# A startup with unread TensorE products, an identity made on GpSimd, W1 in five parts, and other slots for gathers and layer 0

**Trace summary.** The page is one execution under the profiler, slowest core; times in us unless marked ns, Lnnn a source line. Parts: engine busy times, 40 slices in busy tenths (PEclk is TensorE's granted clock), DMA queues, the critical chain, the costliest instruction groups (busy, mean ns, idle before and its releaser), DMA issues.

```text
span 679.8 us, 11247 instructions
## 1 busy us (share of the span) xinstructions
PE 656.3 (97%) x3042; PEld 521.8 (77%) x3042; DVE 555.5 (82%) x1557; ACT 441.2 (65%) x1449; POOL 466.0 (69%) x372
## 2 busy tenths in 40 slices
PE   4889999999999999999999999999999999999997
PEld 3667677777778777777778877877778877777877
DVE  3547899999994599999995589999997489999870
ACT  3454577687763677777773477778775377777851
POOL 6886588888884488888885268787886377444440
PEclk9978999999999999999999899999999999999999
DMA  6022472240403103121221300304040300400000
GB/s 219 8 64 72 125 240 82 55 127 6 124 11 93 39 4 107 27 83 52 72 63 32 95 8 22 113 18 116 18 118 12 106 17 10 120 3 5 1 1 1
DMA packets 38707, 42.30 MB, mean 62 GB/s; under 512 B 18174, under 2 KB 22899, under 8 KB 38516
## 3 DMA queue, kind: packets, MB, share of 16 engines
q1 hardware_dynamic: 32661, 40.23, 19.5%
q0 software_dynamic: 5632, 1.31, 1.9%
q10 hardware_dynamic: 351, 0.05, 0.1%
HBM read 8.89 MB, written 0.00 MB: 13 GB/s over the span
## 4 chain that ended last, share of the span: by engine, by line
PE 69%; DVE 2%; ACT 1%; issue 0%; DVEq 0%
PE p_u L797 16%; PE p_u L799 15%; PE p_u L798 15%; PE p_tower L820 5%; PE p_x L772 4%; PE p_g L811 4%; PE p_x L767 1%; PE p_x L766 1%; PE p_x L769 1%; PE p_tower L847 1%; DVE parts L630 1%; PE p_tower L833 1%; PE p_tower L832 1%; PE p_tower L839 1%; DVE z L589 1%; PE p_tower L840 0%
## 5 line engine op out<-in xcount | busy, mean ns | idle before, releaser
L445 ACT ACTIVATE prod<-p_u,x0t 128x128 f32<-128x128 f32 x1024 | 290.3, 375 | 108.1 <-PE p_u L799 90.5
L630 DVE SCALAR_TENSOR_TENSOR parts<-p_u,x0t,parts 128x128 f32<-128x128 f32 x1024 | 283.3, 340 | 52.0 <-PE p_u L799 43.8
L797 PE MATMUL p_u<-w1h,x1h 128*128 128x512 f32 (+1 forms) x640 | 290.2, 453 | 1.0 <-ACT x1h L426 0.8
L799 PE MATMUL p_u<-w1h,x1l 128*128 128x512 f32 (+1 forms) x640 | 251.7, 393 | 0.0
L798 PE MATMUL p_u<-w1l,x1h 128*128 128x512 f32 (+1 forms) x640 | 251.6, 393 | 0.0
L331 POOL DMA_INDIRECT emb<-table_in,idx_all x176 | 206.2, 1172 | 51.0 <-issue 47.7
L350 POOL TENSOR_TENSOR parts<-parts,prod 128x512 f32<-128x512 f32 x128 | 176.3, 1377 | 63.7 <-ACT prod L445 50.9
L797 PEld LDWEIGHTS p_u<-w1h,x1h 128*128 128x128 f32 x640 | 121.7, 190 | 39.0 <-issue 8.2
L798 PEld LDWEIGHTS p_u<-w1l,x1h 128*128 128x128 f32 x640 | 122.5, 191 | 35.8 <-issue 10.8
L799 PEld LDWEIGHTS p_u<-w1h,x1l 128*128 128x128 f32 x640 | 121.7, 190 | 26.4
L345 POOL TENSOR_TENSOR parts<-prod 128x512 f32<-128x512 f32 x64 | 83.3, 1302 | 77.1 <-ACT prod L445 71.8
(11 more groups left out here) (79 smaller groups left out, 383.3 us busy)
## 6 DMA issues: line engine op xcount, KB each, us to landing
fac_b<-xx SPq DMA_DIRECT2D x90, 234.0 KB
fac_a<-xx SPq DMA_DIRECT2D x45, 78.0 KB
emb<-table_in,idx_all POOLq DMA_INDIRECT x176, 3.8
g_all<-w_in SPq DMA_DIRECT2D x3, 832.0 KB, 8.0
w<-w_in SPq DMA_DIRECT2D x1, 2496.0 KB, 10.0
xx<-xx SPq DMA_DIRECT2D x30, 78.0 KB
fac_b<-xx SPq DMA_DIRECT2D x15, 156.0 KB
bd<-x0t SPq DMA_DIRECT2D x120, 10.0 KB
```

The costliest lines, as they stand in the source:

```text
L445: last = nc.scalar.activation(dst[:, i * H:(i + 1) * H], u[:, i * H:(i + 1) * H], ACT.Copy, scale=x0t[:, par, t, j:j + 1])
L630: nc.vector.scalar_tensor_tensor(out=chain[i][:, p], in0=u[:, i * H:(i + 1) * H], scalar=x0t[:, par, t, j:j + 1], in1=add, op0=ALU.mult, o ...
L797: nc.tensor.matmul(u, xh, wh, start=True, stop=False)
L799: nc.tensor.matmul(u, xl, wh, start=False, stop=True).then_inc(u_full, 1)
```

**Starting point.**

| | before |
|---|---|
| median of 3 runs | 683.77 us (680.81 to 684.93) |
| profiled execution, own time | 681.6 us |
| its span | 679.8 us |
| busy PE / PEld | 656.3 / 521.8 us |
| busy VectorE (DVE) | 555.5 us |
| busy ScalarE (ACT) / GpSimd (POOL) | 441.2 / 466.0 us |
| mean granted TensorE clock | 0.987 |

**Reference program.**

```python
e = jnp.stack([tbl_f[ids[:, f]] for f in range(39)], axis=1)      # (512, 39, 16)
def _cin_layer(X0, Xi, W, b):
    Wr = W.reshape(H, F0_, Fi)
    return jnp.einsum('hjk,bjd,bkd->bhd', Wr, X0, Xi) + b[None, :, None]
Xi = X0
for W, b in Ws:                                                    # W0 (128, 39*39), W1 and W2 (128, 39*128)
    Xi = _cin_layer(X0, Xi, W, b)
    res.append(Xi.sum(axis=2))
z = jnp.concatenate(res, axis=1)
h = jnp.concatenate([z, dense_ctx], axis=1)
h = jnp.maximum(h @ W_top1 + b_top1, 0.0)
h = jnp.maximum(h @ W_top2 + b_top2, 0.0)
y = h @ W_top3
```

**Patch.** Fourteen fp32 products of 192 columns over a block of ones, which nothing reads, run on TensorE before the first gathered rows are there. `eye` and `rep` are made by GpSimd (memset and affine_select) and no longer loaded by six transfers. W1 comes in five parts of 7 and 4 x 8 slices for three of 13; ScalarE and VectorE halve the first two before the slots and the others in slots 1 to 6 of tile 0. GpSimd issues 14 gathers ahead of its first addition (3 of group 1), the other 8 of group 1 after the additions of tile 0, and has other quotas after that. Layer 0 of group 1 moves from slots 30 to 39 to slots 35 to 39, its last step is cut into the first tile and the rest, and its `fac_a` is placed from ScalarE's queue; layer 0 of group 2 moves to slots 13 to 35 and is no longer split in halves, nor are the halves of W0 made before group 1. The buffer of the first layer-0 products (`first_z0`) moves out of `z0`.

```diff
-REP_COLS = XX_ROWS
-F_X0, F_X0_OUT, F_PICK, F_PICK_OUT, F_XT_OUT, F_LAYER0, F_X1 = 0, 1, 3, 4, 5, 7, 7
+REP_COLS = 4 * F
+F_X0, F_X0_OUT, F_PICK, F_PICK_OUT, F_XT_OUT, F_LAYER0, F_X1 = 1, 2, 3, 4, 5, 7, 7
 F_G = 8
-F_S_COLUMNS = 30
-F_S_PAIR = [30 + k for k in range(GROUPS)]
-F_S_ADD = [32 + k for k in range(GROUPS)]
-F_S_X1, F_S_X1L, F_S_Z1 = 38, 39, 31
-F_S_W0 = 16
-GATHER_ORDER = [(M, g) for M in range(2, MACROS * BLOCKS) for g in range(GATHERS)]
-GATHER_QUOTA = [6, 5, 3, 4] + [3] * 4 + [3, 3, 3, 2] * (MACROS * BLOCKS - 2)
-S_COLUMNS = 2
-S_PAIR = [1 + 9 * k // 2 for k in range(GROUPS)]
-S_HIGH = [s + 1 for s in S_PAIR]
-S_LOW = [s + 3 for s in S_PAIR]
-S_ADD = [s + 6 for s in S_PAIR]
+F_S_Z1 = 29
+WARM_UPS = 14
+AHEAD = 3
+GATHER_ORDER = [(M, g) for M in range(1, MACROS * BLOCKS) for g in range(GATHERS)][AHEAD:]
+GATHER_QUOTA = [8, 2, 9, 4, 5, 4, 4, 4, 4, 3, 3, 2] + [3, 3, 3, 2] * (MACROS * BLOCKS - 3)
+W1_PARTS = [(32, 39), (24, 32), (16, 24), (8, 16), (0, 8)]
+W1_SLOT_HIGH = [None, None, 1, 3, 5]
+W1_SLOT_LOW = [None, None, 2, 4, 6]
+S_W0_HIGH, S_W0_LOW = 5, 7
+S_COLUMNS = {1: 35, 2: 13, 3: 2}
+F_S_FAC_A = 33
+S_PAIR = {1: [35, 36, 36, 37, 37, 38, 38], 2: [15 + 3 * k for k in range(GROUPS)],
+          3: [1 + 9 * k // 2 for k in range(GROUPS)]}
+S_ADD = {1: [36, 37, 37, 38, 38, 39, 39], 2: [s + 2 for s in S_PAIR[2]], 3: [s + 6 for s in S_PAIR[3]]}
+S_HIGH = [s + 1 for s in S_PAIR[3]]
+S_LOW = [s + 3 for s in S_PAIR[3]]
+S_X1 = {M: S_ADD[M][-1] for M in (1, 2, 3)}
+S_X1L = {M: min(S_X1[M] + 1, 39) for M in (1, 2, 3)}
+SPLIT_FROM = 3
...
+        top = sb("top", [128, C1 + C2 + 2, BLOCK_B])
+        h1, h2 = top[:, 0:C1, :], top[:, C1:C1 + C2, :]
+        z2, z3 = top[:, C1 + C2, :], top[:, C1 + C2 + 1, :]
+        first_z0 = top[0:ROWS, 0:GROUPS, :]
...
-                for i in range(STACK):
-                    row = -GROUPS * i % F
-                    sp.dma_start(fac_a[i * F:(i + 1) * F, par, :], xx[row:row + F, par, :]).then_inc(a_in[par], 16)
-                if M == 1:
+                if M > 1:
+                    for i in range(STACK):
+                        row = -GROUPS * i % F
+                        sp.dma_start(fac_a[i * F:(i + 1) * F, par, :], xx[row:row + F, par, :]).then_inc(a_in[par], 16)
+                else:
                     sp.wait_ge(w0_summed, 1)
...
-            step = F * H // W1_PARTS
-            for i in range(W1_PARTS):
-                c = slice((W1_PARTS - 1 - i) * step, (W1_PARTS - i) * step)
+            for i, (j0, j1) in enumerate(W1_PARTS):
+                c = slice(j0 * H, j1 * H)
                 sp.dma_start(w1_raw[:, c], w1_d[:, c]).then_inc(w1_in[i], 16)
...
+            nc.gpsimd.memset(eye[:], 1.0).then_inc(eye_set, 1)
+            nc.gpsimd.memset(rep[:], 1.0).then_inc(rep_set, 1)
+            pool.wait_ge(rep_set, 1)
+            nc.gpsimd.affine_select(out=rep[:], in_=rep[:], pattern=[[0, REP_COLS // F], [-1, F]],
+                                    compare_op=ALU.is_equal, fill=0.0, base=0, channel_multiplier=1).then_inc(rep_made, 1)
+            pool.wait_ge(eye_set, 1)
+            nc.gpsimd.affine_select(out=eye[:], in_=eye[:], pattern=[[-1, ROWS]],
+                                    compare_op=ALU.is_equal, fill=0.0, base=0, channel_multiplier=1).then_inc(eye_made, 1)
             pool.wait_ge(idx_made, 1)
             for t in range(TILES):
                 for g in FIRST_PARTS[t]:
                     gather(0, g, first_in[t])
-            for g in range(GATHERS):
+            for g in range(AHEAD):
...
+            def tile_x1():
+                act.wait_ge(l0_added, GROUPS)
+                act.wait_ge(z1_made, 1)
+                act.wait_ge(f_x1l_made, TILES)
+                act.wait_ge(f_x1h_made, TILES)
+                nc.scalar.activation(x1f[:, 0:128], p_x1[:, 0:128], ACT.Identity, bias=b0).then_inc(tile_x1f_made, 1)
+                act.wait_ge(tile_x1f_made, 1)
+                nc.scalar.activation(x1h[:, 1, 0:128], x1f[:, 0:128], ACT.Copy).then_inc(tile_x1h_made, 1)
+                nc.scalar.activation(x1f[:, 128:COLS], p_x1[:, 128:COLS], ACT.Identity, bias=b0).then_inc(x1f_made, 1)
+                act.wait_ge(x1f_made, 1)
+                nc.scalar.activation(x1h[:, 1, 128:COLS], x1f[:, 128:COLS], ACT.Copy).then_inc(x1h_made, 1)
...
-                        if M == 0 and s == F_S_W0:
+                        if M == 0 and s in W1_SLOT_HIGH:
+                            w1_high(W1_SLOT_HIGH.index(s))
...
+            def first_fac_a():
+                act.wait_ge(xx_in, 16 * STACK)
+                for i in range(STACK):
+                    row = -GROUPS * i % F
+                    act.dma_start(fac_a[i * F:(i + 1) * F, 1, :], xx[row:row + F, 1, :]).then_inc(a_in[1], 16)
...
-            act.wait_ge(eye_cleared, 1)
-            act.dma_start(eye[0:2 * F, 0:2 * F], eye_d).then_inc(eye_in, 16)
-            act.dma_start(eye[2 * F:ROWS, 2 * F:ROWS], eye_d[0:F, 0:F]).then_inc(eye_in, 16)
-            for at in range(0, REP_COLS, F):
-                n = min(F, REP_COLS - at)
-                act.dma_start(rep[:, at:at + n], eye_d[0:F, 0:n]).then_inc(rep_in, 16)
-            act.wait_ge(rep_in, 16 * -(-REP_COLS // F))
+            act.wait_ge(rep_made, 1)
...
             w1_high(0)
+            first_x1(0)
             w1_high(1)
-            first_x1(0)
-            w1_high(2)
...
-                if M == 1:
-                    dve.wait_ge(f_l0_full, TILES)
...
+            def tile_x1l():
+                dve.wait_ge(tile_x1h_made, 1)
+                nc.vector.tensor_tensor(out=x1l[:, 1, 0:128], in0=x1f[:, 0:128], in1=x1h[:, 1, 0:128].bitcast(FP32),
+                                        op=ALU.subtract).then_inc(tile_x1l_made, 1)
+            def rest_x1l():
+                dve.wait_ge(x1h_made, 1)
+                nc.vector.tensor_tensor(out=x1l[:, 1, 128:COLS], in0=x1f[:, 128:COLS],
+                                        in1=x1h[:, 1, 128:COLS].bitcast(FP32), op=ALU.subtract).then_inc(x1l_made, 1)
...
-                        if M == 0 and s == F_S_W0 + 2:
+                        if M == 0 and s in W1_SLOT_LOW:
+                            w1_low(W1_SLOT_LOW.index(s))
+                        if M == 1 and s == 0:
+                            rest_x1l()
+                        if M == 1 and s == S_W0_LOW:
                             dve.wait_ge(w0h_made, 1)
...
-            nc.vector.memset(eye[:], 0.0).then_inc(eye_cleared, 1)
+            nc.vector.memset(x0t[:], 1.0).then_inc(ones_set, 1)
             dve.wait_ge(idx_in, 32)
             nc.vector.tensor_tensor(out=idx_all[:], in0=row_of[:], in1=base[:], op=ALU.add).then_inc(idx_made, 1)
-            nc.vector.memset(x0t[:], 1.0).then_inc(ones_set, 1)
             nc.vector.memset(bd[:], 0.0).then_inc(bd_cleared, 1)
...
-                if k in SPLIT and M > 1:
+                if k in SPLIT and M >= SPLIT_FROM:
...
-                    pe.wait_ge(w1l_made, W1_PARTS - js[0] * W1_PARTS // F)
+                    pe.wait_ge(w1l_made, q // 2 + 1)
...
+                        if T == TILES and q == 0:
+                            pe.wait_ge(tile_x1h_made, 1)
+                            pe.wait_ge(tile_x1l_made, 1)
+                        if T == TILES + 1 and q == 0:
+                            pe.wait_ge(x1h_made, 1)
+                            pe.wait_ge(x1l_made, 1)
...
+            ones = x0t[:].rearrange("p a t j -> p (a t j)")
+            pe.wait_ge(ones_set, 1)
+            for _ in range(WARM_UPS):
+                nc.tensor.matmul(p_u[RING - 1][:, 0:192], ones[:, 0:128], ones[:, 128:320], start=True, stop=True)
+            pe.wait_ge(eye_made, 1)
+            pe.wait_ge(rep_made, 1)
```

More of the change, by code:

```diff
@@ L71 @@
 C2 = TOP2 // 128
-W1_PARTS = 3
 TILES_BLOCK = MACROS * TILES
@@ L129, in build @@
         z0 = sb("z0", [ROWS, Z_RING, COLS])
-        first_z0 = z0[:].rearrange("p r c -> p (r c)")[:, 0:GROUPS * 128].rearrange("p (k c) -> p k c", c=128)
         z0h = sb("z0h", [ROWS, HALVES_RING, COLS], FP32R)
@@ L162, in build @@
         idx_in = sem("idx_in")
-        eye_in = sem("eye_in")
+        eye_set = sem("eye_set")
+        eye_made = sem("eye_made")
         w0_in = sem("w0_in")
-        w1_in = [sem(f"w1_in{i}") for i in range(W1_PARTS)]
+        w1_in = [sem(f"w1_in{i}") for i in range(len(W1_PARTS))]
         w2_in = sem("w2_in")
@@ L172, in build @@
         first_in = [sem(f"first_in{t}") for t in range(TILES)]
-        eye_cleared = sem("eye_cleared")
-        rep_in = sem("rep_in")
+        rep_set = sem("rep_set")
+        rep_made = sem("rep_made")
         rep_a_made = sem("rep_a_made")
@@ L208, in build @@
         x1l_made = sem("x1l_made")
+        tile_x1f_made = sem("tile_x1f_made")
+        tile_x1h_made = sem("tile_x1h_made")
+        tile_x1l_made = sem("tile_x1l_made")
         z1_made = sem("z1_made")
@@ L234, in halves_free @@
                 engine.wait_ge(l0_added, GROUPS * (M - 1) + SPLIT[i - HALVES_RING] + 1)
-            elif M > 2:
```

(75 more changed lines are left out.)

6 lines of the change are left out of this document (removed).

**Predicted.** It took the 81 us startup, a chain through TensorE with long waits, as what the change acts on. Savings of 1.5 + 1.9 + 1.8 + 4 + 0.5 less 2 gave 7.7, some 10 us with less VectorE crowding: 674 us, 667 to 680.

**After the run.** Run time went up by 0.94%.

The changed kernel is slower: 689.72 us median (686.58 to 691.24, 12 runs) against 683.32 us (679.18 to 686.60, 12 runs), a ratio of 1.0094 (95% interval 1.0066 to 1.0121). On a second occasion it took 692.61 us beside 683.56 us, ratio 1.0154 (1.0070 to 1.0238). Ratios leave out the runs that took over 1.5% more than the fastest of their kernel, medians and ranges count all. The profiled execution took 686.12 us, its span 684.2 us; it is the fastest of all, so its early part flatters the change.

What follows compares the result with a forecast made beforehand.

Steps and rivals of the forecast that it cites:

- 7.7 us saved ahead of group 1's first slot: Startup up to group 1's first slot: savings of 1.5, 1.9, 1.8, 4 and 0.5 us, less 2 us added.
- 2.3 us more for less crowding on VectorE: VectorE: a little for less crowding, raising the sum from 7.7 to some 10 us.
- the work per slot from group 1's first slot on is nearly the same: Group 1's first slot onward, 599 of 680 us: nearly unchanged work; the change acts on the 81 us before.
- 1 us, the dearer additions: Group 2's layer 0: four unsplit additions of about 1.05 us each, estimated to add 1 us in all.
- 1.5 us in tile 0's layer 0: Tile 0's layer 0 on TensorE: 3.33 us falls to 1.83 if unread products have already raised the clock.
- 1.9 us ahead of it: TensorE between 10 and 15 us: busy 4.20 us, 1.9 us less at the same pace ratio.
- 1.8 us behind it: First quads: nine 384-column products at 0.42 us instead of 0.69 save about 1.8 us.
- 4 us for the gap before tile 1: The 3.0 us wait and slow stretches behind it: shorter waits and earlier GpSimd additions save 4 us.
- the turnover to group 1: Step into group 1: waits 0.82 us; a first step of one tile should give 0.5 us back.
- The way to a slower kernel that I named: GpSimd's identity delays gathers 3 us, group 1's layer 0 is late at slot 35, TensorE slows: 688 us; slower 0.04.

**Why the prediction was wrong.**

I forecast 674 us, 667 to 680, faster by 1.4%; it is slower by 0.9% (689.7 us for 683.3), and on a second occasion by 1.5% (692.6 for 683.6). The sum was 7.7 us saved ahead of group 1's first slot, and 2.3 us more for less crowding on VectorE, which came from no row and which no run shows. (A group is 32 samples in four tiles of ten slots; in its 40 slots the next group's layer 0 is prepared from gathered rows.)

**The step that failed first: that the work per slot from group 1's first slot on is nearly the same, and that the change acts on the startup alone.** Group 1's 40 slots took 35.3 us before and 41.7 and 43.7 us in two traces of the changed kernel, and 39.0 to 44.2 us in every kernel that had group 2's layer 0 in its new slots and unsplit. I priced that part of the change at 1 us, the dearer additions; the later slots and the new order of gathers I priced at nothing.

**The main cause, shown by putting it back.** With gathers, slots and halves of layer 0 as before and only the startup changed, the kernel took 683.9 us (678.7 to 695.6; ratio 0.999, 0.995 to 1.004), the whole change beside it 692.6 us (689.9 to 694.2; ratio 1.015, 1.007 to 1.024); group 1 fell from 43.7 to 35.8 us. So about 9 us, by the ratios 11, are lost through the new schedule for gathers and layer 0 of the next groups. In the changed kernel's first trace the 6.4 us of group 1 are 3.2 us in which TensorE had no work, mostly waits for a VectorE product two slots ahead of it in program order, about 1.7 us through a granted clock of 0.96 in place of 1.00 behind these waits, and 1.5 us of dearer work. In the second trace TensorE had no work for 5.2 us. 3.7 us of that are one wait: VectorE got TensorE's signal 1.9 us after the recorded end of the matmul, and the product stood behind the additions that needed it.

**Which part of the schedule is settled only in part, and from one trace each.** With the gathers alone put back, group 1 still took 39.0 us for 35.8 with the slots and halves back as well: slots and unsplit additions cost about 3.2 us; that kernel's times, 683 to 702 us, settle nothing. With the additions moved to six slots behind their products the waits for products went to nothing and the clock stayed at 1.00. Group 1 took 39.6 us all the same: 1.5 us more work, so the 1 us for the unsplit additions was nearly right, and 1.9 us of waiting for group 2's input, because the last addition had moved to the last slot. Moving group 1's layer 0 back to its old slots, alone or with that, left the kernel at 691 to 694 us. What the unsplit additions cost in the old slots was not tried. Longer runs of gathers, put into the kernel with the changed startup alone, raised groups 1 and 2 from 71.2 to 76.6 us by making VectorE's products longer where GpSimd's additions run beside them, and the time to 692.9 us (ratio 1.013, 1.004 to 1.022). In the changed kernel's own first trace the products were not longer on average (0.80 us against 0.81), though the one behind its longest wait was (1.24 us); so that collision is not the bulk of what it lost there. Nor are late rows: VectorE waited for no rows in group 1 in either trace of it. What the new gathers add to the 3.2 us, by which way, stays open.

**The second failed step: 7.7 us from the startup.** I expected the unread products to bring TensorE to its faster pace for good, 1.5 us in tile 0's layer 0, 1.9 us ahead of it and 1.8 us behind it (by its own numbers, nine times 0.27 us, the last is 2.4). In the first trace most of that is there: tile 0's layer 0 took 1.80 us for 3.33, the first slot started 4.3 us earlier, tile 3 7.9 us earlier. But that execution was the earliest of those that I have traces of. In the second trace of the same kernel the granted clock was 1.00 from 5.0 to 11.5 us, under the unread products and the first rows, and 0.50 from 11.6 to 21.7 us: layer 0 took 3.33 us again. In the nine traces of kernels with the unread products the clock came up under them at 4.4 to 7.0 us; it was down to half again by 11.2 to 13.6 us in seven, and by 17.1 and 17.3 us in the two in which it had come up last (6.8 and 7.0 us). Only in these two layer 0 took 1.80 us. So that gain hung on when the clock came up, which differs here between two traces of one kernel (6.8 and 4.7 us). In the eight of them besides the first, layer 0 took 3.3 us five times, the first slot started at 17.7 to 20.8 us, against 19.8 before, and group 1 at 81.3 to 91.0 us, against 81.0. In all eight one of the first two kinds of matmul ran at the lower pace (0.66 us for 384 columns or 0.80 us for 512), and in the first trace the 512-column one did. The startup alone took 683.9 us for 683.6 before; the change without the unread products took 691.8 us, with them 692.6. The waits that I counted as gone (4 us for the gap before tile 1) came back in other places: a wait of 2.2 us before tile 2 in the first trace, of 3.7 us in the second. The gap of 3.0 us before tile 1 stood, in the trace of before, behind a signal of TensorE that came 4.0 us after the recorded end of its matmul, and I had taken it for work that the change moves.

**The third: that what is won ahead of group 1 stays won.** I gave the turnover to group 1 0.5 us back; tile 3, whose last five slots now hold all of group 1's layer 0, took 21.5 us for 15.7 in the first trace. When the placing of group 1's gathered rows (`fac_a`) alone was moved five slots earlier, tile 3 fell to 16.0 us and group 1 rose to 44.2 us, and the time stayed at 691.8 us. I did not follow GpSimd's stream either: with nine gathers of group 2 placed behind tile 2's additions, the last of them ends at 71 to 84 us for 59 us before. What that lateness costs is not shown.

**What held, and what was luck.** The first gathered rows came at 9.09 us (9.15 before) and at 9.1 to 9.3 us in all traces with the unread products, so GpSimd's identity delayed nothing there; without them they came at 10.5 us in the one trace. The way to a slower kernel that I named, with group 1's layer 0 late at slot 35 and TensorE losing its pace, at 688 us, came near the time by luck in part: it named tile 3 and not group 1, where the larger and steadier loss is, and it held the identity guilty too.

**What to carry to other kernels.**

When a change moves work of an engine that runs its stream in order, price every stage in which the work now stands and every wait of the others behind it, not only the stage that the change is about: here the stage that was priced at 1 us took 4 to 9 us more. Before a startup gain read from one trace is believed, look at a second trace of the same kernel: here the first slot came at 15.5 and at 17.7 us in two traces of one kernel, and as late as 20.8 us in a kernel that differs from it only in one later slot. Place a helper's additions by what they run beside: a two-input VectorE product beside a GpSimd addition can take three times as long (2.25 us for 0.68).

**What the runs showed of the hardware that was not expected.**

TensorE's signals can come later than its records end. In the kernel with group 1's slots put back, ScalarE waits for tile 0's layer 0 (timeline):

```profile
12.82 2.63 PE L786 MATMUL p_x<-top,w 117*128 117x128 f32 x14 [0.63 <-DVE top L606]
...
18.29 0.37 ACT L408 ACTIVATE x1f<-p_x,cols 128x128 f32<-128x128 f32 x1 [4.74 <-remote]
```

The matmuls end at 15.45 us in the records, whose ends are modelled, and the semaphore that frees ScalarE rises at 18.27 us. "remote" in such a row means that no recorded instruction ended near the rise. In the kernel before the same happens in one stretch, from 33.9 to 38.3 us, before tile 1 (recorded end 29.93, rise 33.90 us); that is the wait of 3.0 us that I had counted on to go. In the traces of all kernels with the change there is at least one such place before tile 2 or earlier, with signals 1.0 to 8.0 us late, several of them 0.05 us apart, and in five of those with the changed gathers one in group 1, 1.0 to 2.0 us late; from group 3 on the lateness stays below 0.6 us. Most of these bursts end 1 to 2 us after a run of five or more gathers on GpSimd, but a run of five made for the purpose in group 1 had none, so the cause is open.
